# Later steps for the routing tail of the last items of attention, in a fused attention and mixture-of-experts kernel

## The chip, the cores and the metric

One Trainium2 chip, one core of it. The metric is device time in microseconds (us) of one execution; lower is better. The engines are TensorE (PE; its weight loads are PEld), VectorE (DVE), ScalarE (ACT), GpSimd (POOL) and SyncE (SP, which issues most DMAs).

## What is computed

The input is 8 sequences of 512 tokens with 256 features, fp32. All of it runs in one program:

```
x = hidden                                    # (8, 512, 256)
h = layernorm(x)
h = h + global_latent_attn(rmsnorm(h))        # causal, 16 heads of 16, 4 KV heads
h = h + local_gqa_attn(rmsnorm(h))            # causal window of 64
x = x + layernorm(h)                          # x1
f = layernorm(x)
top 2 of 8 experts by f @ gate_w, softmax of the two
out = sum over the two of weight * ((silu(f @ w1) * (f @ w3)) @ w2)
x = x + layernorm(out)
```

## The kernel before

**Items and halves.** Attention is 16 items: for each sequence b the global layer (0, b), and later the local layer (1, b). `ITEMS` (line 65) gives the order; items 12 to 15 are the local layers of sequences 4 to 7. The program walks over "halves" k = -2 to 16 (`HALVES`, line 69). Half k holds the scores and exponentials of item k; among them are placed the projections of item k + 2, the restacking of item k + 1, and the output projection of item k - 1. A half of a local item has 12 steps s, one score chunk and one exponential (`exp_chunk`, line 846) each; a step is written (k, s) here. TensorE makes the chunks in pairs at even steps (lines 786 to 788), into two score buffers, so chunk c waits for exponential c - 2 (line 652).

**The tail of a sequence.** When item (1, b) has its output, sequence b goes through a tail of 18 named pieces (`FLOW`, line 119): "load" (SP loads the input x into `Xres`, line 522), "stats0" (DVE sums and statistics, `tail_1`), "rstd0" (ACT root, `tail_rsqrt`, a logarithm at line 874 and an exponential at 876), "shift" (DVE, line 1105), "ff" (ACT scaling, line 950), "x1" (DVE add, line 1111), "stats1" (DVE), "store" (SP stores x1, line 543), "rstd1" (ACT root), "f" (DVE scaling, line 1120), "f_turn0/1" (PE transposes, line 754), "f_turned0/1" (copies by ACT, line 962, and DVE, line 1130), "logits" (PE, line 764), "picks" (DVE top 2, `tail_5`), "ranks" (PE, lines 775 and 777, and on ACT one small exponential, line 957, that waits for `weights_v` from picks), "slots" (DVE `tail_6`, then 8 scattering DMAs on POOL, line 608). `tail_flow(b)` (line 123) says at which (k, s) each piece stands.

**What sets the order.** Each engine's program is a fixed list written from these tables: `half(k)` of SP (line 513), POOL (591), PE (780), ACT (907) and DVE (1187). An engine runs its list in order; a wait in it holds all that is behind. Within one step ACT puts the exponential first, then the work of the items, then the pieces of the tail; DVE puts `normalise` (line 1070; transposes the attention output OP and divides it) first, then the low parts of the split (1068), the residual (1096), rope and `qk_norm` (1060), then the tail's pieces in the order stats0, shift, x1, stats1, f, f_turned1, picks, slots.

**Shared resources that the change touches.** Three PSUM banks PR go round in the order of a table (`bank_table`, line 149), computed from the same placements: moving a piece that uses one ("f_turn", "logits", "ranks") changes which work waits for which bank. `Xres` is single: the load for sequence b waits until x1 of b - 1 has landed in DRAM (`x1_out`, line 524) and until "f" of b - 1 is done (line 525), and SP issues nothing else meanwhile. Behind it stands `restack(k + 1)` (line 487), at step 2 of the short halves: it stores the split queries and keys of the next item to DRAM, and `load_stacks` (line 497) reads them back into `QS` and `KS`, one pair for each of four groups g. The scores of an item's group wait for these two loads (lines 649 and 650).

```
522                    for b in tails_at("load", k, s):
523                        if b > 0:
524                            sp.wait_ge(x1_out, b * 16)
525                            sp.wait_ge(f_ready, b)
...
528                    if s == at["split"][2] and 0 <= k + 1 < NK:
529                        if k >= 0:
530                            restack(k + 1)
```

**The end.** Half 16 has no exponentials; it holds the output of item 15 and the tails of sequences 6 and 7. "ff" of sequence b writes a buffer `Ff` that b - 2 used, so it waits for the scatters of b - 2 (lines 947 and 948). Then DVE makes the table of tiles, the pads are written, and the experts' part (`experts`, line 1228) loops over tiles of 256 rows.

Of the kernel before, what the change touches and what calls it, by code (L numbers as in the profile page):

```python
# [122 lines left out]
def tail_flow(b):  # L123

    k, n = 2 * b + 5, 2 * b + 6
    at = [(k, 0), (k, 7), (k, 8), (k, 9), (k, 10), (k, 12), (k, 13), (k, 14), (k, 14), (k, 15), (k, 17), (k, 17),
          (k, 18), (k, 18), (k, 19), (n, 0), (n + 1, 1), (n + 1, 3)]
    if b == 3:
        at[16:] = [(n + 1, 8), (n + 1, 9)]
    if b > 3:  # L130
        k, n = b + 9, b + 10
        at = [(k, 0), (k, 5), (k, 6), (k, 7), (k, 7), (k, 8), (k, 9), (k, 10), (k, 10), (k, 11), (n, 1), (n, 1),
              (n, 2), (n, 2), (n, 3), (n, 4), (n, 6), (n, 8)]
    if n == NK:
        at[5:] = [(k, 9), (k, 9), (k, 10), (k, 10), (k, 11), (n, 1), (n, 1), (n, 1), (n, 1), (n, 4), (n, 5), (n, 5),
                  (n, 6)]
    if k == NK:
        at = [(k, s) for s in (1, 4, 5, 5, 5, 6, 6, 7, 6, 7, 7, 7, 7, 7, 8, 8, 8, 9)]
    return dict(zip(FLOW, at))


TAILS = [tail_flow(b) for b in range(B)]


# [1622 lines left out]
```

## Time and profile before

| | us |
|---|---|
| median of 3 runs | 1290.88 |
| the runs | 1285.92 to 1292.92 |
| the profiled execution, its own time | 1293.29 |
| its span in the trace | 1291.5 |

| engine | busy us | share |
|---|---|---|
| PE | 1126.9 | 87% |
| DVE | 881.4 | 68% |
| ACT | 602.2 | 47% |
| POOL | 248.7 | 19% |

The exponentials, and so the halves 0 to 15, lie between 49 and 587 us. The experts' first matmul starts at 644.65 us and their last ends at about 1261 us. A share of busy time over the whole span mixes these two parts; what a placement inside attention is worth has to be read from the time just around it, engine by engine.

### The profile page before, as it was taken

How to read it: one execution, taken by the hardware profiler on the slowest of the kernel's cores; microseconds unless marked ns; L12 is line 12 of the kernel's file. 1: busy time of each engine (PE TensorE's matmuls, PEld its weight loads, DVE VectorE, ACT ScalarE, POOL GpSimd, SP SyncE). 2: the span in 40 equal slices, each digit the busy share in tenths (PEclk: the TensorE clock that was granted, in tenths of full speed). 3: DMA queues.
4: the chain of work that ended last, by engine and by line, in shares of the span. 5: the costliest groups of instructions: out<-in, count | busy, mean ns of one | idle time of the engine just before them, and what ended most of it. 6: DMA issues, size and time to landing. Idle time of an engine off the chain costs nothing. (4 is left out here: it accounts for less than half of the span.)

```text
span 1291.5 us, 30055 instructions
## 1 busy us (share of the span) xinstructions
PE 1126.9 (87%) x9302; PEld 946.3 (73%) x9302; DVE 881.4 (68%) x2511; ACT 602.2 (47%) x1196; POOL 248.7 (19%) x218
## 2 busy tenths in 40 slices
PE   4889999898989988775099999999999999999990
PEld 2455566565656566554099999999999999999990
DVE  6455567776776767556576776767677777767667
ACT  4667776766675766432222422424242423224226
POOL 3211111112131311224312111112211111221220
PEclk9899999999999999887599999999999999999995
DMA  8788668788686868846542424343342425234236
GB/s 273 173 193 179 166 164 193 181 181 219 164 213 151 214 151 194 228 119 201 157 137 49 106 38 98 58 103 61 73 92 26 122 41 124 34 63 101 35 85 211
DMA packets 147572, 173.42 MB, mean 134 GB/s; under 512 B 61032, under 2 KB 115560, under 8 KB 143336
## 3 DMA queue, kind: packets, MB, share of 16 engines
q1 hardware_dynamic: 130984, 148.15, 45.9%
q0 software_dynamic: 13440, 17.97, 8.1%
q10 hardware_dynamic: 3008, 5.79, 1.2%
q8 instruction: 46, 0.75, 0.3%
q14 instruction: 94, 0.77, 0.2%
HBM read 112.69 MB, written 59.16 MB: 133 GB/s over the span
## 5 line engine op out<-in xcount | busy, mean ns | idle before, releaser
L1446 PE MATMUL HB<-hx,hi 128*128 128x256 f32 x1152 | 322.7, 280 | 28.0 <-DVE lx L1596 28.0
L1446 PE MATMUL HB<-lx,hi 128*128 128x256 f32 x1152 | 322.1, 280 | 0.0
L1446 PE MATMUL HB<-hx,lo 128*128 128x256 f32 x1152 | 321.9, 279 | 0.0
L856 ACT ACTIVATE probs<-SC 128x1024 f32<-128x1024 f32 (+2 forms) x288 | 251.9, 904 | 145.0 <-PE SC L632 90.7
L1527 ACT ACTIVATE gate_s<-HB 128x256 f32<-128x256 f32 x288 | 107.7, 381 | 333.1 <-PE HB L1446 327.7
L1446 PEld LDWEIGHTS HB<-hx,hi 128*128 128x128 f32 x1152 | 218.7, 190 | 28.0 <-DVE lo L1576 28.0
L1416 POOL DMA_INDIRECT ys<-ysb,dest_u x72 | 117.7, 1634 | 522.3 <-ACT ysb L1511 486.9
L1446 PEld LDWEIGHTS HB<-lx,hi 128*128 128x128 f32 x1152 | 216.9, 188 | 0.0
L1446 PEld LDWEIGHTS HB<-hx,lo 128*128 128x128 f32 x1152 | 216.9, 188 | 0.0
L1628 DVE TENSOR_TENSOR prod<-gate_s,HB 128x256 f32<-128x256 f32 x288 | 120.8, 419 | 130.3 <-ACT gate_s L1527 86.3
L1456 PE MATMUL YB<-hi,hh 128*128 128x256 f32 x576 | 162.9, 283 | 7.6 <-DVE lh L1632 7.0
L1456 PE MATMUL YB<-hi,lh 128*128 128x256 f32 x576 | 159.9, 278 | 0.0
L1456 PE MATMUL YB<-lo,hh 128*128 128x256 f32 x576 | 159.9, 278 | 0.0
L632 PE MATMUL SC<-QS,KS 128*128 128x256 f32 x608 | 121.8, 319 | 33.8 <-ACT probs L856 17.3
L632 PEld LDWEIGHTS SC<-QS,KS 128*128 128x128 f32 x608 | 96.9, 200 | 63.7 <-issue 32.6
L699 PE MATMUL OP<-probs,VA 128*32 128x192 f32 (+4 forms) x2048 | 141.8, 397 | 0.0
L1632 DVE TENSOR_TENSOR lh<-prod,hh 128x256 fp32r<-128x256 f32 x288 | 122.5, 425 | 9.8
L597 POOL TENSOR_TENSOR R<-R,T 128x320 f32<-128x320 f32 x64 | 55.4, 865 | 350.7 <-DVE T L1050 350.7
L1078 DVE STREAM_TRANSPOSE turned<-OP 128x512 f32<-128x512 f32 x64 | 45.7, 714 | 107.4 <-PE OP L699 107.4
L1456 PEld LDWEIGHTS YB<-hi,hh 128*128 128x128 f32 x576 | 108.6, 189 | 11.8 <-DVE lh L1632 11.8
L1456 PEld LDWEIGHTS YB<-lo,hh 128*128 128x128 f32 x576 | 108.7, 189 | 0.0
L1456 PEld LDWEIGHTS YB<-hi,lh 128*128 128x128 f32 x576 | 108.1, 188 | 0.0
(160 smaller groups left out, 1615.1 us busy)
## 6 DMA issues: line engine op xcount, KB each, us to landing
QS<-q_stack SPq DMA_DIRECT2D x64, 512.0 KB, 10.6
KS<-k_stack SPq DMA_DIRECT2D x64, 384.0 KB, 8.7
raw<-in_w SPq DMA_DIRECT2D x96, 256.0 KB, 3.5
q_stack<-hl_q SPq DMA_DIRECT2D x64, 256.0 KB
xg<-xs SPq DMA_DIRECT2D x152, 64.0 KB, 2.0
k_stack<-hl_k SPq DMA_DIRECT2D x32, 256.0 KB
ys<-pads SPq DMA_DIRECT2D x1, 4352.0 KB, 16.3
Hs<-in_x SPq DMA_DIRECT2D x8, 512.0 KB, 9.9
```

The costliest lines, as they stand in the source:

```text
L597: nc.gpsimd.tensor_tensor(R[:, t, :], R[:, t, :], T2[:, t % 2, :], ALU.add).then_inc(rot_ready, 1)
L632: return mm(spread(out[:, at:at + 1], [[stride, HPG], [1, 64]]), KS[:, g, version, kt * P:(kt + 1) * P], spread(q, [[S, HPG], [1, 64]]), s ...
L699: last = mm(OP[32 * h:32 * h + 32, kt * P:kt * P + w], VA[k % VRING][:, kt, g, :], weights(k, g, kt, h), start=(kt == 0 and l == 0), stop= ...
L856: return nc.scalar.activation(spread(probs[:, 0, at:at + 1], dst), spread(SC[c % 2][:, 512 * bank:512 * bank + 1], src), ACT.Exp, scale=SCALE)
L1078: v.transpose(turned[:, :], OP[:, :]).then_inc(op_read, 1)
L1416: nc.gpsimd.indirect_dma_start(dram["ys"], bass.IndirectOffsetOnAxis(ap=dest_u[:, s, m:m + 1], axis=0), ys[:, s, m, :], None, compute_op=A ...
L1446: last = mm(out, w[:, a, c], x[:, s, a, :], start=(a == 0 and p == 0), stop=(a == DH - 1 and p == 2))
L1456: last = mm(YB[s][:, m, :], h[:, k, m * P:(m + 1) * P], w[:, f, :], start=(f == 0 and m == 0 and p == 0), stop=(f == FC - 1 and m == MT // ...
L1527: nc.scalar.activation(gate_s[:, k, :], HB[k][:, 0:MT], ACT.Silu).then_inc(silu_done, 1)
L1628: v.tensor_tensor(prod[:, k, :], gate_s[:, k, :], HB[k][:, MT:2 * MT], ALU.mult).then_inc(gated, 1)
L1632: v.tensor_tensor(lh[:, k, :], prod[:, k, :], hh[:, k, :].bitcast(F32), ALU.subtract).then_inc(h_lo, 1)
```

## The change

Four pieces of the tail of sequences 4, 5 and 6 (ff, x1, stats1 and rstd0, with others behind them) get later steps. Nothing is computed differently.

| piece | b = 4: before, after | b = 5: before, after | b = 6: before, after |
|---|---|---|---|
| stats0 | (13,5), same | (14,5), same | (15,5), same |
| rstd0 | (13,6), (13,7) | (14,6), (14,7) | (15,6), (15,7) |
| shift | (13,7), same | (14,7), same | (15,7), same |
| ff | (13,7), (13,9) | (14,7), (14,9) | (15,7), (15,8) |
| x1 | (13,8), (13,10) | (14,8), (14,10) | (15,9), same |
| stats1 | (13,9), (13,10) | (14,9), (14,10) | (15,9), same |
| store | (13,10), (13,11) | (14,10), (14,11) | (15,10), same |
| rstd1 | (13,10), (14,0) | (14,10), (15,0) | (15,10), same |
| f | (13,11), (14,1) | (14,11), (15,0) | (15,11), same |
| f_turn0, f_turn1 | (14,1), (14,3) | (15,1), (15,2) | same |
| f_turned0 | (14,2), (14,4) | (15,2), same | same |
| f_turned1 | (14,2), (14,4) | (15,2), (15,3) | same |
| logits | (14,3), (14,5) | (15,3), same | same |
| picks | (14,4), (14,6) | (15,4), same | same |
| ranks | (14,6), (14,8) | (15,6), same | same |
| slots | (14,8), (14,10) | (15,8), same | same |

"load" stays everywhere, and sequence 7 is as before.

```
@@ -129,10 +129,13 @@
         at[16:] = [(n + 1, 8), (n + 1, 9)]
     if b > 3:
         k, n = b + 9, b + 10
-        at = [(k, 0), (k, 5), (k, 6), (k, 7), (k, 7), (k, 8), (k, 9), (k, 10), (k, 10), (k, 11), (n, 1), (n, 1),
-              (n, 2), (n, 2), (n, 3), (n, 4), (n, 6), (n, 8)]
+        at = [(k, 0), (k, 5), (k, 7), (k, 7), (k, 9), (k, 10), (k, 10), (k, 11), (n, 0)]
+        if b == 4:
+            at += [(n, 1), (n, 3), (n, 3), (n, 4), (n, 4), (n, 5), (n, 6), (n, 8), (n, 10)]
+        else:
+            at += [(n, 0), (n, 2), (n, 2), (n, 2), (n, 3), (n, 3), (n, 4), (n, 6), (n, 8)]
     if n == NK:
-        at[5:] = [(k, 9), (k, 9), (k, 10), (k, 10), (k, 11), (n, 1), (n, 1), (n, 1), (n, 1), (n, 4), (n, 5), (n, 5),
+        at[4:] = [(k, 8), (k, 9), (k, 9), (k, 10), (k, 10), (k, 11), (n, 1), (n, 1), (n, 1), (n, 1), (n, 4), (n, 5), (n, 5),
                   (n, 6)]
     if k == NK:
         at = [(k, s) for s in (1, 4, 5, 5, 5, 6, 6, 7, 6, 7, 7, 7, 7, 7, 8, 8, 8, 9)]
```

## Rows read from the trace of the kernel before

**Rows 1.** Busy time by stretch (us): PE, PEld, DVE, ACT, POOL, clock, DMA share, GB/s
```profile
500.00:520.00 20.00, 14.13 (x143) 9.47 (x145) 15.92 (x53) 12.85 (x27) 5.11 (x6) 0.78 0.79 199
...
660.00:680.00 20.00, 20.00 (x175) 20.00 (x174) 13.50 (x39) 5.10 (x13) 3.57 (x2) 1.00 0.21 29
```

**Rows 2.** Timeline of ACT: start us, us, engine, line; idle before and what ended it
```profile
507.56 2.07 ACT L950 ACTIVATE Ff<-Hs,bias,rr 128x256 f32<-128x256 f32 x4 [2.99 <-DVE bias L1105]
...
515.84 0.30 ACT L874 ACTIVATE lnv<-mv,eps_ln 128x4 f32<-128x4 f32 x1 [2.36 <-DVE mv L988]
...
543.91 0.30 ACT L874 ACTIVATE lnv<-mv,eps_ln 128x4 f32<-128x4 f32 x1 [2.99 <-DVE mv L988]
...
553.21 0.30 ACT L874 ACTIVATE lnv<-mv,eps_ln 128x4 f32<-128x4 f32 x1 [2.48 <-DVE mv L988]
...
577.78 0.30 ACT L874 ACTIVATE lnv<-mv,eps_ln 128x4 f32<-128x4 f32 x1 [2.99 <-DVE mv L988]
...
598.90 2.07 ACT L950 ACTIVATE Ff<-Hs,bias,rr 128x256 f32<-128x256 f32 x4 [1.88 <-DMA xs<-Ff,slot_u]
```

**Rows 3.** Timeline of PE, halves 13 to 15
```profile
515.04 1.19 PE L632 MATMUL SC<-QS,KS 128*128 128x256 f32 x4 [0.75 <-issue]
...
521.43 1.50 PE L709 MATMUL PR<-const,R 128*64 128x128 f32 x12
525.11 1.22 PE L754 MATMUL PR<-const,Ff 128*128 128x128 f32 x8 [2.18 <-DVE hl_k L1068]
526.09 1.07 PE L632 MATMUL SC<-QS,KS 128*128 128x256 f32 x7
...
534.13 1.07 PE L632 MATMUL SC<-QS,KS 128*128 128x256 f32 x7
...
551.07 0.74 PE L632 MATMUL SC<-QS,KS 128*128 128x256 f32 x4
554.55 0.75 PE L632 MATMUL SC<-QS,KS 128*128 128x256 f32 x4 [2.75 <-ACT probs L856]
...
559.23 1.07 PE L632 MATMUL SC<-QS,KS 128*128 128x256 f32 x7
...
566.96 1.84 PE L632 MATMUL SC<-QS,KS 128*128 128x256 f32 x7
```

**Rows 4.** Timeline of DVE, in halves 13 and 14
```profile
512.23 1.72 DVE L1111 TENSOR_TENSOR Xres<-Xres,Ff 128x1024 f32<-128x1024 f32 x1
...
541.35 0.17 DVE L1145 TENSOR_TENSOR diff<-mx 128x4 f32<-128x4 f32 x1
```

**Rows 5.** Timeline of the DMAs that SP issues, around x1 of sequence 4
```profile
507.25 0.55 SPq L509 DMA_DIRECT2D QS<-q_stack  x1
...
510.71 0.51 SPq L509 DMA_DIRECT2D QS<-q_stack  x1
513.98 0.37 SPq L545 DMA_DIRECT2D x<-Xres  x1
...
525.17 0.38 SPq L526 DMA_DIRECT2D Xres<-in_x  x1
525.90 1.19 SPq L483 DMA_DIRECT2D k_stack<-hl_k  x2
...
539.63 0.55 SPq L509 DMA_DIRECT2D QS<-q_stack  x1
```

**Rows 6.** Landing (last number, us) of the QS and x1 issues at 507.25, 510.71, 513.98 and 539.63
```profile
QS<-q_stack SPq DMA_DIRECT2D x1, 512.0 KB, 7.7
...
QS<-q_stack SPq DMA_DIRECT2D x1, 512.0 KB, 12.6
...
x<-Xres SPq DMA_DIRECT2D x1, 512.0 KB, 11.2
...
QS<-q_stack SPq DMA_DIRECT2D x1, 512.0 KB, 8.0
```

**Rows 7.** Timeline of POOL: the first of sequence 3's eight scatters
```profile
518.05 0.98 POOL L608 DMA_INDIRECT xs<-Ff,slot_u  x1 [5.18 <-DVE slot_u L1185]
```

## The prediction

> **What bounds the kernel now.** I read the busy time by stretches first, to see where TensorE isn't the limit. In the experts' part it is busy all the time at full clock, 2.4 GHz [rows 1]; nothing placed in attention changes that part, it can only start earlier or later. In the last halves no engine is full: between 500 and 520 us TensorE has 14.1 of 20 us, DVE 15.9, ACT 12.9, and TensorE's granted clock is down to 0.78 on average, a mix of its two levels, 2.4 and 1.2 GHz [rows 1]. So these halves are bound by who waits for whom in fixed lists. The timeline of ACT comes next: it shows five idle times of 2.4 to 3.0 us in front of a root or a scaling of the tail, each ended by DVE [rows 2]. Exponentials stand behind these. The timeline of PE shows which of them it feels: the second chunk of item 15 at 554.55 waited 2.75 us for the exponential that the root at 553.21 held up [rows 2, 3]. Last I read SP's DMAs and their landings, since scores also need QS and KS. The first chunk of item 14 starts at 515.04, and the QS that it needs, issued at 507.25, landed 7.7 us later, at 514.95 [rows 3, 5, 6]: that start is held by a load and by nothing that the change moves. The QS of item 15's first group lands at 539.63 + 8.0 = 547.6, 3.4 us before its chunk starts at 551.07 [rows 3, 5, 6].
>
> **The change, part by part.** No instruction is added or removed.
>
> *Half 13.* rstd0 moves behind exponential 7 and ff behind exponential 9, so ACT doesn't stand still 2.99 us for the shift at 507.56, and with rstd1 in half 14 it saves the 2.36 us at 515.84 [rows 2]. The eleventh and twelfth exponentials would, by my walk through the timelines, be done by about 512. But item 14 can't begin before 514.95, so at its first chunk the gain is nothing. The cover is the load; if it were gone, about 4 us would come out.
>
> *Start of half 14.* The second chunk waits no more for the last exponential and comes about 1.2 us earlier. rstd1 at (14,0) now waits for stats1, which on DVE stands behind `normalise` and `qk_norm`: with x1 (1.72) and its statistics (the 3.6 us from x1 at 512.23 to the root at 515.84 are both together [rows 2, 4]) behind `qk_norm`, they end at about 517.5, so ACT waits a little there, in place of the wait at 515.84: no loss. The parts' transposes (521.43) come 1.3 us earlier, at about 520. Then comes the real gain: before, the transposes of f waited 2.18 us for a bank that a low part released, and the chunks 2 and 3 stood behind them, at 526.09 [rows 3]. f_turn is now at step 3, behind these chunks, so they follow the parts (1.5 us [rows 3]) at about 521.5: 4.6 us earlier. The output projection, f_turn (1.2 us) and the next pair follow; the logits no longer stand in front of chunks 4 and 5, which come at about 527.3 and not at 534.13 [rows 3], 6.8 us earlier, of which the logits' 2 us, with the wait for their copies, come back in front of chunks 6 and 7. I carry 3.5 us at step 6.
>
> *Middle of half 14.* rstd0 behind exponential 7 takes away the 2.99 us at 543.91 [rows 2]. What comes instead: picks is now at (14,6), behind a `normalise`, and the small exponential of "ranks" at (14,8) waits for it, with exponential 9 and ff queued behind, and PE's ranks with chunks 10 and 11. Picks' release, the difference at 541.35 [rows 4], has one more `normalise` in front of it now (an estimate of 2 us) in a half that runs 3 us earlier: ACT is held until 540.5 to 542.5, some 3 us. So of the 6 us that halves 13 and 14 would have earned, the last exponential of half 14 gets to about 546 to 547.5.
>
> *The start of item 15.* Here the DMA chain decides. SP's list holds: the store of x1 of sequence 4 at 513.98, landing 11.2 us later; the load of Xres, which waits for that landing and goes at 525.17; behind it the restack at 525.90; then the stacks' loads, the first QS at 539.63 [rows 5, 6]. The change moves each of these in no list but the store, by one step. x1 now comes behind `normalise` and `qk_norm` and ends at about 515.5 where it ended at 513.95 [rows 4], so the store is issued 1.5 us later. It stands in the queue behind a QS load issued at 510.71 that landed 12.6 us later, at 523.3 [rows 5, 6], so I expect it to land at about 525 as before; from both sides: 0 to 1.5 us later. The restack's other wait, the low part that PE waited for until 525.11 [rows 3], comes some 2 us earlier, but the restack stays behind the Xres load: no gain. So QS is in at 547.6, and item 15 starts then: 3.5 us earlier than 551.07, whatever ACT has saved.
>
> Here a rule speaks against the change. The 8 scatters of sequence 3 (POOL, first at 518.05 [rows 7]) come some 7 us earlier, as slots of sequence 3 at (13,9) no longer stands behind x1 and stats1 of sequence 4 on DVE; they run beside a DMA system with a share of 0.79 [rows 1]. The Trainium skill (DMA: Bandwidth & Descriptors, "Queues, rings and completion order") says that each DMA engine takes turns between the queues that have work for it; by that rule, the scatters take turns with the x1 store and it lands later, and what was taken is given back after 525, where fewer scatters are left. No row shows the size of it; the bound from rows is that store's own 11.2 us against the 7.7 of the next one, so up to 3.5 us [rows 6].
>
> *Half 15.* rstd1 (15,0) finds its statistics ready (x1 and stats1 stand in front of slots now), so the 2.75 us of PE at 554.55 go [rows 3]. From the second chunk to chunks 2 and 3 it was 4.7 us (554.55 to 559.23), with f_turn in between (1.2 us by its row in half 14); now 547.6 + 0.75 + 4.7 - 1.2 = 551.8, 7.4 us before 559.23 [rows 3]. There it gives some back: f_turn of sequence 5 is now behind these chunks and behind the output projection, whose input a `normalise` delivers at about 553.7; the copy of ACT at (15,2) holds exponential 3 until about 557, and the logits stand about 1 us later behind chunks 2 and 3 than they did, and in front of chunks 4 and 5. So these start at about 560.6, and not at 566.96 [rows 3]: **6.4 us earlier**. For sequence 6 the piece that decides is the scaling ff, which waits for the shift, which is on DVE behind the second `normalise`: same chain, so moving its root (2.99 us at 577.78 [rows 2]) pays nothing more: exponential 8 slips in, the rest is as before.
>
> *Behind it.* The scatters of sequence 5 follow slots at (15,8), 6.4 us earlier; ff of sequence 7 waits for their landing at 598.90 [rows 2], so it keeps the gain. From there to the first expert matmul no piece moves.
>
> **The sum.** 3.5 us at the start of item 15 (551.07 less 547.6), plus 2.7 us of the wait that goes (second chunk 3.48 us behind the first, now 0.75), plus 1.2 us of f_turn that no longer stands in front of chunks 2 and 3, makes 7.4; less 1.0 us (from both sides: 0 to 2) for f_turn and the logits in their new place = 6.4 us. The profiled execution's own time is 1293.29, its span 1291.5 with 1.8 around it: 1293.3 - 6.4 = 1286.9. It was 2.4 above the median of 1290.88, so against the median 1284.5.
>
> **The rivals.**
>
> *The cover is thinner (chance 0.2).* The stacks of item 15 land sooner, or TensorE keeps the higher clock, since it is idle for less: its weighted speed here is 0.78 of full [rows 1], and 5% of its 14 us in each of four such stretches is 2.8 us. For it: the restack's own data are ready 2 us earlier. Against it: SP's queue is held by the store. Without the gate the start of item 15 would be at about 546, gain 8; with the clock 9 to 11. Time: 1281.5.
>
> *The store of x1 lands later (chance 0.2).* The arbitration of the last part, with 1.5 us of later issue and the 3.5 us of bound above: gate at 550 to 552, so the gain at item 15 is about nothing and only the 2.75 us stay. Time: about 1288.
>
> *The waits only move (chance 0.08).* The new waits of ACT (for picks at (14,8), for f_turn at (15,2)) and of PE (for ranks) cost as much as the old ones. Each is 3 us by my walk, about the size of the ones removed. Time: 1290.9.
>
> *Slower (chance 0.07).* One mechanism: SP stands in front of the Xres load while the restack of item 15 is ready. If x1 of sequence 4 slips far behind on DVE (behind `normalise`, which waits for PE, and `qk_norm`, which waits for ACT), the store goes at, say, 523 and lands at 534; the restack follows, QS lands at 556.5, and item 15 starts 5.4 us later than before, less the 2.75 us: 2.7 us slower, 1293.6. It decides from a landing of the store at about 531.5 (525.2 + 6.4), and 0.5% are passed only from a landing at 538. For it: two waits in front of x1 that weren't there. Against it: both are over by 514.5 in my walk.
>
> **How the numbers follow.** My forecast has 0.45. A measurement of this kernel tells about 0.5% from no change, that is 6.45 us: 1284.4 and 1297.3. The forecast stands on that line, so I halve it: 0.22 of it and the first rival make faster 0.42; the other 0.23, the later store 0.2, the moved waits 0.08 and most of the slower rival 0.02 make same 0.53; slower 0.05. The range goes from the thin cover's 1280.5 (most of its 9 to 11 us) up to the unchanged case, 1291.5.
>
> **What would show it.** Right: in the profile after, ACT has no idle time over 1 us in front of a tail root in halves 13 to 15, but one in front of the small exponential of ranks in half 14; the first chunk of item 14 still starts near 515; chunks 2 and 3 of item 14 stand before f_turn at 521 to 522; the Xres load goes near 525 with the restack behind it; the first chunk of item 15 starts at 547 to 548, exactly when QS has landed; the first expert matmul starts near 638.3 where it was 644.65; the experts' part has the same length. Wrong: an Xres load later than 527 (later store); item 15 starting later than its QS has landed (waits only moved); an experts' part that isn't of the same length, since I take it as fixed.

## The result

| | median us | ratio to before | 95% interval |
|---|---|---|---|
| before | 1291.61 (17 runs) | | |
| changed | 1283.31 (17 runs) | 0.9938 | 0.9925 to 0.9952 |

The change makes the kernel 0.6% faster, some 8 us (interval 6.2 to 9.7). The forecast was 1284.5, a gain of 6.4 us. The prediction put the smallest change that can be told from none at 0.5%, 6.45 us: the forecast lies just inside it and the measured gain just outside. The profiled execution of the changed kernel has a span of 1278.2 us, 13.3 less than the one of before. That difference overstates the change: 3.8 us of it are there before the first piece that moved. From the first expert matmul to the end of the span both traces have 646.8 us, so nothing of it is in the experts' part. So I put both traces on one clock that starts where SP issues the first QS load of item 13, an issue that the change leaves alone: 477.17 us before, 473.39 after. "Rel" below is the time since that issue. "Chunks 2, 3" is the pair of score chunks made at step 2, and so on.

| rel us | before | after | earlier by |
|---|---|---|---|
| first chunk of item 14 | 37.87 | 38.15 | -0.3 |
| chunks 2, 3 of item 14 | 48.92 | 43.78 | 5.1 |
| chunks 6, 7 of item 14 | 61.88 | 55.41 | 6.5 |
| first chunk of item 15 | 73.90 | 71.65 | 2.3 |
| chunks 2, 3 of item 15 | 82.06 | 76.33 | 5.7 |
| chunks 4, 5 of item 15 | 89.79 | 84.29 | 5.5 |
| chunks 6, 7 of item 15 | 95.74 | 87.62 | 8.1 |
| first expert matmul | 167.48 | 158.05 | 9.4 |

The timeline of PE after, the lines that answer to [rows 3] (start us, us, what; idle before and what ended it):

```profile
511.54 2.05 PE L635 MATMUL SC<-QS,KS 128*128 128x256 f32 x8 [5.86 <-DMA QS<-q_stack]
...
515.91 1.50 PE L712 MATMUL PR<-const,R 128*64 128x128 f32 x12
517.17 1.07 PE L635 MATMUL SC<-QS,KS 128*128 128x256 f32 x7
...
519.15 1.99 PE L723 MATMUL PR<-WO,OT 128*128 128x256 f32 x8
520.98 1.19 PE L757 MATMUL PR<-const,Ff 128*128 128x128 f32 x8
521.92 1.06 PE L635 MATMUL SC<-QS,KS 128*128 128x256 f32 x7
...
545.04 2.05 PE L635 MATMUL SC<-QS,KS 128*128 128x256 f32 x8 [5.21 <-DMA QS<-q_stack]
...
549.72 1.10 PE L635 MATMUL SC<-QS,KS 128*128 128x256 f32 x7
...
557.68 1.07 PE L635 MATMUL SC<-QS,KS 128*128 128x256 f32 x7
```

Both items now start the moment their first QS has landed; TensorE waited 5.86 and 5.21 us for it. In [rows 3] the first chunk of item 14 started 0.1 us behind the landing with less idle time, and that of item 15 3.4 us behind it. What halves 13 and 14 saved beyond these two landings is in these two waits. In half 14 the order is the one foreseen: chunks 2 and 3 directly behind the parts' transposes, then the output projection, f_turn and chunks 4 and 5.

The timeline of ACT after, answering to [rows 2]:

```profile
504.20 2.08 ACT L953 ACTIVATE Ff<-Hs,bias,rr 128x256 f32<-128x256 f32 x4
...
513.87 0.30 ACT L877 ACTIVATE lnv<-mv,eps_ln 128x4 f32<-128x4 f32 x1
...
531.71 0.30 ACT L877 ACTIVATE lnv<-mv,eps_ln 128x4 f32<-128x4 f32 x1
...
536.82 0.21 ACT L960 ACTIVATE expd<-diff 128x4 f32<-128x4 f32 x1 [2.29 <-DVE diff L1148]
...
547.19 0.29 ACT L877 ACTIVATE lnv<-mv,eps_ln 128x4 f32<-128x4 f32 x1
...
565.87 0.30 ACT L877 ACTIVATE lnv<-mv,eps_ln 128x4 f32<-128x4 f32 x1 [1.25 <-DVE mv L991]
...
586.51 2.07 ACT L953 ACTIVATE Ff<-Hs,bias,rr 128x256 f32<-128x256 f32 x4 [0.23 <-DVE bias L1108]
```

The waits of 2.99, 2.36, 2.99 and 2.48 us are gone; the new one in front of the small exponential of ranks is 2.29 us. The root of sequence 6 still waits 1.25 us (2.99 before).

### The profile page after: what moved, and what is told of

It is laid out like the page before. It is cut to its first block, busy times and chain, and to the rows that moved or that the text cites. A ratio compares the mean times of both kernels' runs of the same rounds, so it can differ in the third digit from the quotient of the medians.

```text
span 1278.2 us, 30055 instructions
## 1 busy us (share of the span) xinstructions
PE 1117.3 (87%) x9302; PEld 941.7 (74%) x9302; DVE 881.3 (69%) x2511; ACT 601.8 (47%) x1196; POOL 249.2 (19%) x218
## 3 DMA queue, kind: packets, MB, share of 16 engines
q1 hardware_dynamic: 130984, 148.15, 46.1%
## 4 chain that ended last, share of the span: by engine, by line
PE 42%; DVE 6%; issue 1%; ACT 1%; DVEq 0%; ACTq 0%; SPq 0%; DMA 0%
PE HB L1449 28%; PE YB L1459 14%; DVE lo L1579 2%; DVE prod L1631 1%; DVE cst L1660 1%; DVE hh L1633 1%; DVE lh L1635 1%; DVE got L1652 1%; ACT hi L1491 1%; ACT got L1549 0%; DVEq L1333 0%; DVE cmv L1664 0%; ACT gate_s L1530 0%; ACTq L1333 0%; DMA xm<-xs 0%
## 5 line engine op out<-in xcount | busy, mean ns | idle before, releaser
L1459 PEld LDWEIGHTS YB<-hi,hh 128*128 128x128 f32 x576 | 108.6, 189 | 11.7 <-DVE lh L1635 11.7
## 6 DMA issues: line engine op xcount, KB each, us to landing
QS<-q_stack SPq DMA_DIRECT2D x64, 512.0 KB, 10.8
```

What stands on the lines that cost most here:

```text
L1459: last = mm(YB[s][:, m, :], h[:, k, m * P:(m + 1) * P], w[:, f, :], start=(f == 0 and m == 0 and p == 0), stop=(f == FC - 1 and m == MT // ...
```

## Experiments

All ran beside the kernel before; "rel" is as above. The ratio is to before.

| run | ratio (95%) | first chunk of item 15, rel | first expert matmul, rel |
|---|---|---|---|
| sequence 4 alone | 0.9941 (0.9921 to 0.9961) | 70.48 | 160.47 |
| sequence 5 alone | 0.9945 (0.9926 to 0.9965) | 71.94 | 159.11 |
| sequence 6 alone | 1.0003 (0.9985 to 1.0020) | 75.45 | 168.01 |
| changed, Xres at (14,3) | 0.9952 (0.9935 to 0.9968) | 71.76 | 159.88 |
| sequence 4, f_turn to slots | 0.9951 (0.9935 to 0.9968) | 72.22 | 162.52 |
| sequence 4, rstd0 to f | 0.9994 (0.9976 to 1.0011) | 72.55 | 161.10 |
| changed, slots of 3 at (13,11) | 0.9947 (0.9927 to 0.9967) | 71.93 | 160.23 |
| changed, Xres at (14,3) and cut | one execution, no ratio | 67.73 | 154.76 |
| changed, fill at both starts | 0.9942 (0.9919 to 0.9964) | 70.21 | 157.39 |
| changed, fill in half 16 | 0.9934 (0.9909 to 0.9958) | 70.37 | 155.75 |
| changed, both fills | 0.9926 (0.9904 to 0.9948) | 70.45 | 155.89 |
| changed, Xres at (14,5) | 0.9976 (0.9961 to 0.9991) | 68.96 | 160.37 |

A warning on the last two columns: they are one execution each. The sixth run's trace has the experts 6.4 us earlier than the trace of before, and its 12 timed runs say 1.0 +- 0.2%. So gains are taken from ratios, and from traces only places inside halves 14 and 15. These places vary too. "Fill in half 16" is the changed kernel's program up to that half, and has item 15 at 70.37 where the changed kernel has 71.65; "sequence 6 alone" is the program of before up to (15,6), and has 75.45 for 73.90. A difference under about 1.5 us at the start of item 15 says nothing by itself.

**One sequence at a time.** The three edits are the table rows of one sequence each, for instance

```
-        at = [(13, 0), (13, 5), (13, 6), (13, 7), (13, 7), (13, 8), (13, 9), (13, 10), (13, 10), (13, 11), (14, 1), ...]
+        at = [(13, 0), (13, 5), (13, 7), (13, 7), (13, 9), (13, 10), (13, 10), (13, 11), (14, 0), (14, 1), (14, 3), ...]
```

for b = 4 only.

> Only sequence 4 has the new steps; 5 and 6 stand as in the kernel before. Theory 1 (what counts are the chunks' starts behind the two loads of QS): chunks 2 and 3 of item 14 come 4 to 5 us earlier, but item 15 can't start before its QS has landed, and the waits of ACT for the root and scaling of sequence 5 in half 14 are still there; gain 2 to 4 us, ratio to before about 0.9977. Theory 2 (each wait of ACT that goes pays its own length, 2.99 + 2.36 us in half 13): gain 5 us, ratio 0.996, and the first chunk of item 14 is earlier against the landing of its QS.

> Only sequence 5 has the new steps. Theory 1: the gain of the whole change sits here, as item 15 needs only to be ready when its QS lands, and half 14 with its two waits for sequence 5 gone is ready within 1.5 us of that; gain 5 to 7 us, ratio 0.995. The first chunk of item 15 starts at the landing of its QS or up to 1.5 us later. Theory 2: the waits in front of the roots, 2.99 and 2.48 us, go: 5.5 us, but less the new wait of ACT for the transposes of f at (15,2), 3 us: gain 2.5 us, ratio 0.998.

> Only the root and the scaling ff of sequence 6 stand one step later. Theory 1: ff waits for the shift, and this for normalise on DVE, as before; nothing gained, ratio 1.000 within 0.001 (at most 1 us from TensorE's chunks 9 to 11). Theory 2: 2.99 us in front of the root go, ratio 0.998.

Measured: 0.9941, 0.9945 and 1.0003. So sequence 4 alone gives 7.6 us, sequence 5 alone 7.1, sequence 6 nothing; the sum is 14.7 and the whole change gives 8.0. Sequence 6 is as theory 1 had it. Sequence 5 alone gained what theory 1 had, at the top of its range, but not quite as it had it: the first chunk of item 15 starts 2.0 us behind the landing of its QS (541.73 + 7.0) and not at most 1.5, and it waits for an exponential:

```profile
550.77 1.39 PE L632 MATMUL SC<-QS,KS 128*128 128x256 f32 x8 [1.71 <-ACT probs L856]
```

Sequence 4 alone gained at least twice what I expected. The reason is in half 15 of that run, from PE's timeline:

```profile
544.78 2.02 PE L632 MATMUL SC<-QS,KS 128*128 128x256 f32 x7 [2.42 <-ACT probs L856]
...
548.59 2.04 PE L632 MATMUL SC<-QS,KS 128*128 128x256 f32 x8 [0.57 <-issue]
```

TensorE's wait for ACT in half 14 is still there (2.42 us; ACT itself stands 5.14 us there, waiting for the shift of sequence 5), but that place is 1.9 us earlier (rel 66.67, before 68.59), and the half ends before item 15's QS has landed, at 541.25 + 7.3 = 548.55. And all 8 matmuls of the first two chunks run in one go: the 2.75 us of [rows 3] between first and second chunk are gone, though sequence 5's root wasn't moved: it is over before QS lands (its x1 was stored at 545.33, the root ran at 547.19). So the two gains are to a large part the same gain. With sequence 4's edit item 15 starts at the landing, with sequence 5's 2.0 us behind it, and in both its first two chunks run in one go. At chunks 4 and 5 of item 15 the three traces are together: 84.44 (sequence 4), 83.84 (sequence 5), 84.29 (both and sequence 6), where before has 89.79. I had counted the wait as removed by sequence 5's edit alone.

**The two halves of sequence 4's edit.** Of its 18 pieces, first only f_turn to slots later, then only rstd0 to f.

> Of sequence 4 only the pieces from f_turn on stand later, at (14,3) to (14,10); its root, scaling, x1 and the rest of half 13 stand as before, and so do sequences 5 and 6. Theory 1 (the gain of sequence 4 is that chunks 2 and 3, and 4 and 5, of item 14 no longer stand behind its transposes and logits): chunks 2 and 3 still some 3 us earlier behind the first chunk than before, gain 4 to 6 us, ratio 0.996. Theory 2 (the gain comes from the waits of ACT in half 13): ratio 1.000.

> The complement: of sequence 4 the pieces of half 13, rstd0 to f, stand later, and f_turn to slots stand as before, as do sequences 5 and 6. Theory 1: the waits of ACT in half 13 are hidden by the landing of item 14's QS, which holds its first chunk; f at (14,1) makes the transposes of f wait as long as before or longer, so chunks 2 and 3 come as late as before; gain 0 to 1.5 us, ratio 0.9995. Theory 2: 5 us, ratio 0.996.

Measured: 0.9951 and 0.9994. With f_turn to slots later alone, chunks 2 and 3 come 7.24 us behind the first chunk of item 14, where it was 11.05 before and 5.63 after. With rstd0 to f later alone they come 9.93 us behind. Three lines of PE in that run show why the two waits removed in half 13 pay next to nothing:

```profile
518.57 2.05 PE L632 MATMUL SC<-QS,KS 128*128 128x256 f32 x8 [5.89 <-DMA QS<-q_stack]
...
527.65 1.09 PE L754 MATMUL PR<-const,Ff 128*128 128x128 f32 x8 [3.45 <-DVE Ff L1120]
528.50 1.67 PE L632 MATMUL SC<-QS,KS 128*128 128x256 f32 x7
```

The saved time turned into 5.89 us of waiting for QS, and f_turn, still at step 1, now waits 3.45 us for f itself with the chunks behind it. Theory 1 holds on both sides by the ratios: 6.3 of the 8 us (interval 4.1 to 8.4) are to be had by moving PE's transposes and logits behind the score chunks. The moves of half 13 give 0.8 us (interval -1.4 to 3.1). That isn't shown to be zero: that run's trace has chunks 4 and 5 of item 15 at 87.30, 2.5 us earlier than before.

**What holds the start of item 15.** My prediction had it that SP's wait in front of the Xres load holds the restack. The edit is the first entry of sequence 5's row.

```
-            5: [(14, 0), (14, 5), ...
+            5: [(14, 3), (14, 5), ...
```

> The changed kernel, with one placement more: SP's load of Xres for sequence 5 stands at (14,3), behind the restack of item 15, and not at (14,0) in front of it. Theory 1 (SP's wait for the landing of x1 of sequence 4 holds the restack): the restack starts with the low part, some 4 us earlier, QS lands at about 541 where it was 545.0, the first chunk of item 15 comes 3.5 to 4.5 us earlier, and so do the experts; ratio to before 0.991. Theory 2 (the DMA engines are the limit between 500 and 530 us, so an earlier restack only takes turns with the stacks of item 14): QS lands at most 1 us earlier, ratio 0.9935 as the changed kernel.

Measured: 0.9952, and the first chunk at 71.76, where the changed kernel has 71.65. The queue did what was asked: the restack went at 46.1 and not 50.1, the first QS was issued at 60.87 and not 63.90. But that QS took longer to land; the first line is from the changed kernel's DMA issues, the second from this run's:

```profile
QS<-q_stack SPq DMA_DIRECT2D x1, 512.0 KB, 7.7
```

```profile
QS<-q_stack SPq DMA_DIRECT2D x1, 512.0 KB, 10.8
```

3.0 us earlier out, 3.1 us longer on the way. SP's wait held the issue, and in its new place the load took back what that gave. The next run takes the suspected cost away: at the same place the load is cut to 8 numbers for each partition, so the kernel leaves out most of sequence 5's input, and its x1 is computed from stale data.

```
+                        nt, nd = (1, 8) if b == 5 else (TT, D)
-                        sp.dma_start(Xres[:, :, :], ...
+                        sp.dma_start(Xres[:, 0:nt, 0:nd], ...
```

> The changed kernel with the load of Xres for sequence 5 behind the restack, as in the run before with that placement, and cut to 8 numbers of each partition: 512 KB less to move, so sequence 5's x1 is wrong and its tokens can go to other experts; only the time up to the first expert matmul is compared. Theory 1 (DMA engines are the limit: what was moved behind the restack stood in front of the stacks' loads and took their turns): the first QS of item 15, issued 3 us earlier, now also lands 2.5 to 3 us earlier, about 68.5 to 69 us behind the first QS issue of item 13, where it was 71.6, and item 15 starts then. Theory 2 (the rate of these loads is set by something else, as by the 3 loads that are issued together): it lands at 71 or later.

Measured: item 15 starts at 67.73, 4 us earlier than with the whole load in that place. From PE's timelines, with the load and without it:

```profile
546.42 1.83 PE L632 MATMUL SC<-QS,KS 128*128 128x256 f32 x7 [5.24 <-DMA QS<-q_stack]
```

```profile
545.97 1.22 PE L633 MATMUL SC<-QS,KS 128*128 128x256 f32 x8 [1.54 <-DMA QS<-q_stack]
```

So a load between the restack's stores and that QS costs its bytes: theory 1 for this placement. It doesn't say yet what holds the changed kernel, whose load stands in front of the restack. The last run of this kind puts the whole load behind that QS, at (14,5), and leaves nothing out.

> The changed kernel with SP's load of Xres for sequence 5 at (14,5), behind the loads of KS and QS for item 15's first group; nothing is left out. Theory 1 (the DMA engines are the limit ahead of item 15, and 512 KB in front of its first QS cost some 3 to 4 us): the first QS of item 15 lands and its first chunk starts about 68 us behind the first QS issue of item 13, as in the run with the cut load, where the changed kernel has 71.6; x1 of sequence 5 then waits for Xres, which gives 1 to 2 us back; 1 to 3 us gained over the changed kernel, ratio to before 0.992. Theory 2: x1 of sequence 5, with the root that holds ACT's second exponential of item 15 behind it, comes so late that all is given back or more: ratio 0.994 to 0.996, with ACT idle for 2 us or more in front of the root at (15,0).

Measured: item 15 starts at 68.96, as theory 1 had it, and the ratio is 0.9976, slower than the changed kernel, more so than theory 2 had it. DVE's timeline of this run and ACT's show where it went:

```profile
547.12 1.23 DVE L1111 TENSOR_TENSOR Xres<-Xres,Ff 128x1024 f32<-128x1024 f32 x1 [3.43 <-DMA Xres<-in_x]
```

```profile
550.23 0.30 ACT L874 ACTIVATE lnv<-mv,eps_ln 128x4 f32<-128x4 f32 x1 [3.48 <-DVE mv L988]
```

x1 waits for its input, the root at (15,0) for x1, and exponential 1 of item 15 for the root. The 2.7 us at the start cost more than that further on: chunks 4 and 5 of item 15 are at 86.38, 2.1 us behind the changed kernel's. (The ratios are 4.9 us apart, the experts in the two traces 2.3.)

Side by side, SP's rows of the changed kernel, of the load at (14,3) and of the load at (14,5) answer the question of this part better than any one run:

```profile
522.79 0.38 SPq L529 DMA_DIRECT2D Xres<-in_x  x1
523.53 1.18 SPq L486 DMA_DIRECT2D k_stack<-hl_k  x2
...
537.29 0.55 SPq L512 DMA_DIRECT2D QS<-q_stack  x1
```

```profile
520.74 1.19 SPq L483 DMA_DIRECT2D k_stack<-hl_k  x2
...
525.65 4.41 SPq L526 DMA_DIRECT2D Xres<-in_x  x1
...
535.53 0.55 SPq L509 DMA_DIRECT2D QS<-q_stack  x1
```

```profile
520.96 1.19 SPq L483 DMA_DIRECT2D k_stack<-hl_k  x2
...
536.72 0.55 SPq L509 DMA_DIRECT2D QS<-q_stack  x1
537.36 0.53 SPq L526 DMA_DIRECT2D Xres<-in_x  x1
```

| | restack, rel | first QS of item 15 issued, rel | us to land |
|---|---|---|---|
| changed | 50.14 | 63.90 | 7.7 |
| fill in half 16 (same program up to there) | 50.91 | 63.02 | 7.3 |
| Xres at (14,3) | 46.08 | 60.87 | 10.8 |
| Xres at (14,3) and cut | 45.56 | 60.62 | 7.0 |
| Xres at (14,5) | 45.43 | 61.19 | 7.7 |

In the changed kernel that QS lands as fast as with the load behind it; what is late there is its issue, by 2.7 us against the last row, and the restack in front of it, by 4.7. SP stands there until x1 has landed, at 512.01 + 10.8 = 522.8; f of sequence 4, for which it waits too, is done 2 us before that. The issue varies: the four traces with the load in its old place and the scatters early (these two and the two with a fill in front of items 14 and 15) have it at 62.55 to 63.90, the three with the load moved at 60.62 to 61.19. The DMA engines aren't full there either, as its stretches show (columns as in [rows 1]; the last but one is the DMA share):

```profile
528.00:530.00 2.00, 2.00 (x15) 2.00 (x15) 0.61 (x5) 0.12 (x1) 0.00 (x0) 0.75 0.53 196
...
534.00:536.00 2.00, 1.13 (x21) 0.57 (x20) 1.86 (x9) 0.53 (x2) 0.00 (x0) 1.00 0.25 96
```

So in the changed kernel the start of item 15 is held by what stands in front of the restack in SP's list, the wait for x1 and the load, as the prediction had it; with the load behind that QS item 15 starts at 68.96, where those four traces have 70.21 to 71.65. How these 1.3 to 2.7 us divide between SP's wait and the 512 KB of the load isn't shown: no run cuts the load and keeps the wait.

**Do the earlier scatters push back the store of x1?** Sequence 3's slots from (13,9) to (13,11).

> The changed kernel with slots of sequence 3 at (13,11) and not (13,9): its 8 scatters are issued some 7 us later, as in the kernel before, and x1 of sequence 4 has 2 us of other work less in front of it on DVE. Theory 1 (the scatters take turns with the stacks' loads and with the store of x1): QS of item 14 lands up to 1 us earlier, x1 of sequence 4 lands 1 to 3 us earlier, item 15 starts 1 to 2 us earlier; ratio to before 0.9925. Theory 2 (the scatters don't matter to the other queue): only the 1 us by which x1 is ready earlier shows, and the time is as the changed kernel's, 0.994.

Measured: 0.9947. The scatters start at 41.6 (changed kernel 34.5). QS of item 14 lands no earlier: its first chunk is at 38.29 (38.15). The store of x1 is issued 1.07 us earlier (37.55, was 38.62) and lands in 10.5 us. That is no sign of turns taken from it: with the scatters early it landed in 10.8, 10.9 and 11.7 us (the changed kernel and the two with one fill), and with the scatters late, in the kernel before, in 11.2. The restack starts 1.2 us earlier (48.9, was 50.1), beside the last scatters, yet the first QS of item 15 is issued at 65.0 (63.90), and item 15 starts at 71.93 (71.65): what was won before the restack is lost behind it. Whether the scatters took it there is not shown. Theory 2 has the time right. Of theory 1, x1 of sequence 4 does land 1.4 us earlier, but 1.1 of that is its issue, and nothing of it reaches item 15.

**Is the low clock behind the two waits a cost?** In the changed kernel's first wait the granted clock falls. These are its stretches (us; PE, PEld, DVE, ACT, POOL busy; granted clock; DMA share; GB/s):

```profile
504.00:508.00 4.00, 1.57 (x22) 0.89 (x20) 3.72 (x18) 3.97 (x9) 0.96 (x2) 1.00 0.83 202
508.00:512.00 4.00, 0.46 (x2) 0.49 (x3) 3.91 (x8) 0.50 (x2) 3.39 (x3) 0.56 1.06 216
512.00:516.00 4.00, 4.00 (x45) 2.69 (x45) 1.78 (x8) 2.44 (x4) 3.09 (x4) 0.58 1.03 228
516.00:520.00 4.00, 4.00 (x43) 3.31 (x44) 3.77 (x8) 3.27 (x6) 2.52 (x3) 1.00 1.04 342
```

TensorE had stood idle from 505.7 to 511.5; the clock went from its high level (1.00, 2.4 GHz) to the low one (0.50, 1.2 GHz) and was back at about 515. Three kernels fill waits with matmuls that nobody reads: one ahead of the first chunks of items 14 and 15, one in half 16, and one in both places.

```
+                if i == 0 and g == 0 and k in (14, 15):
+                    pe.wait_ge(exped, c - 1)
+                    fill(SC[c % 2], 18)
...
+                    if k == NK and s in (5, 7):
+                        pe.wait_ge(exped, CHUNK0[NK])
+                        fill(SC[0], 16 if s == 5 else 24)
```

> The changed kernel, and TensorE runs 18 extra bf16 matmuls of 512 columns (about 4 us at the high clock, 8 at the low) into a score buffer that is free, in the time in which it waits for the QS of items 14 and 15. Theory A (the two waits for the stacks cost twice: after each the granted clock is 0.50 for some 5 us, and chunks and products then run at half the rate): the granted clock stays at 1.00 behind both waits, 1 to 3 us gained over the changed kernel, ratio to before 0.9920. Theory B (behind these waits other engines set the pace, so the low clock is hidden): ratio 0.994 as the changed kernel's.

> The changed kernel, with 16 and 24 such matmuls in half 16, ahead of ranks of sequence 6 and ahead of f_turn of sequence 7, where TensorE waits for DVE. Theory A (at the end every piece stands in one chain, and the low clock makes f_turn of sequence 7 take 1.97 and its logits 3.55 us where those of sequence 6 took 1.09 and 1.85): 2 to 2.6 us gained, ratio to before 0.9918. Theory B (the chain of scatters on POOL sets the end): nothing gained, 0.994.

> Both of these. Theory A: 3 to 5 us over the changed kernel, ratio to before 0.990. Theory B: 0.994.

Measured: 0.9942, 0.9934 and 0.9926, against the changed kernel's 0.9938; with these intervals none is told from it. The fill did hold the clock behind item 14's start:

```profile
506.00:510.00 4.00, 2.10 (x24) 1.34 (x25) 3.72 (x18) 3.97 (x10) 1.21 (x2) 1.00 0.88 206
510.00:514.00 4.00, 3.72 (x20) 1.84 (x18) 3.90 (x9) 0.25 (x1) 3.39 (x3) 1.00 1.02 207
514.00:518.00 4.00, 4.00 (x58) 3.31 (x57) 3.23 (x12) 3.38 (x7) 3.08 (x4) 1.00 1.03 234
518.00:536.00 18.00, 14.23 (x158) 10.99 (x156) 12.42 (x45) 8.29 (x17) 2.46 (x3) 1.00 0.77 235
```

Chunks 2 and 3 follow 3.88 us behind the first and not 5.63, so the low clock did cost 1.75 us there, which is in front of the next landing: the time is as theory B had it. In half 16 the fill brought f_turn of sequence 7 from 1.97 to 1.09 us. Its logits went from 3.55 to 2.44 with both fills, but only to 3.48 with this fill alone, where the clock was low again when they ran. The first scatters of sequences 6 and 7 start 12.10 us apart in the changed kernel, 11.08 with this fill and 10.41 with both, and eight scatters of 0.96 + 0.30 us take 10.1: after 1.7 us gained, POOL leaves 0.3 more, less than the 2 to 2.6 of theory A. A gain of 1 to 1.7 us is smaller than these intervals can show. No version is shown to be faster than the changed kernel.

## Why the prediction was right, and where not

- **Half 13 pays nothing, as QS of item 14 holds it.** Right: the first chunk of item 14 moved by -0.3 us, and the moves of half 13 alone gave 0.9994 (0.9976 to 1.0011).
- **Chunks 2 and 3 of item 14 come 4.6 us earlier through f_turn.** Right: 5.1, and f_turn to slots alone gives 0.9951. I carried 3.5 us at step 6; it was 6.5: chunks 4 and 5 came 8.4 us earlier (rel 48.53, before 56.96) and not 6.8, and the logits took back 2.0.
- **A new wait for picks, some 3 us.** Right in place; 2.29 us.
- **Item 15 starts when its QS lands, 3.5 us earlier.** Right that it starts then (idle until "DMA QS"). The size was 2.3 us in this pair of traces, as QS was issued 1.4 us later (63.90, before 62.46): the store of x1 was issued 1.8 us later, and the Xres load went 1.4 us later. I had 1.5 for the issue and took the landing as unchanged, with 0 to 1.5 as its bounds, so this lies at the edge of them; and the start varies by up to 1.5 us between traces.
- **SP's list is the cover.** Right, and near in size: "without the gate" I had item 15 start 1.6 us earlier (546 for 547.6), and with the load at (14,5) it starts 1.3 to 2.7 us earlier. The 3.5 to 4.5 us that I expected of the load at (14,3) were wrong, as that left out the second cover just behind: the load between restack and QS cost 3 us in landing. Put behind QS, it cost x1 3.43 us of waiting.
- **The arbitration, up to 3.5 us.** Not found: the store landed in 10.5 us with the scatters put back and in 10.8 to 11.7 without, but in 11.2 in the kernel before. The Trainium skill (DMA: Bandwidth & Descriptors, "Queues, rings and completion order") says that each DMA engine takes turns between the queues it has work for; no run here shows a cost of that for the store that stands out of this spread.
- **Half 15: 6.4 us at chunks 4 and 5.** 5.5 us. That the wait of 2.75 us goes was right, that sequence 5's edit is needed for it was wrong: it goes with sequence 4's alone.
- **Sequence 6 pays nothing.** Right: 1.0003.
- **The signs.** One failed: ACT has waits over 1 us in front of two roots of sequence 6 in half 15 (1.25 and 1.40 us). The experts' part has the same length, as taken. On the clock of before (3.8 us added) the Xres load went at 526.6 (near 525 foreseen, 527 a sign of being wrong), item 15 started at 548.8 (547 to 548), and the first expert matmul at 635.2 (638.3).
- **Behind it nothing changes.** Too low, by the profiled executions at least: 5.5 us at chunks 4 and 5 become 9.4 at the experts. From chunks 4, 5 to 6, 7 of item 15 it took 5.95 us before and 3.33 after; before, the granted clock was low there:

```profile
564.00:568.00 4.00, 3.37 (x21) 3.40 (x22) 0.53 (x1) 0.00 (x0) 0.00 (x0) 0.73 0.01 4
568.00:572.00 4.00, 4.00 (x25) 2.79 (x25) 1.39 (x3) 1.79 (x3) 0.00 (x0) 0.50 0.00 0
```

 and after it was high:

```profile
560.00:568.00 8.00, 6.68 (x95) 5.16 (x94) 7.26 (x37) 3.63 (x8) 0.00 (x0) 1.00 0.02 6
```

 The rest is the wait of 1.88 us for sequence 5's scatters [rows 2], now 0.23 us and for DVE. How much of the 2.6 us of clock belongs to the change stays open. The kernels whose half 15 is as before up to these chunks have these two pairs 5.5 (sequence 4 alone), 6.2 (sequence 6 alone), 5.5 and 3.3 us apart (the two halves of sequence 4), those with the changed half 15 between 3.3 and 5.0. So the short distance comes with either code, though more often with the new one. That the time (8.0 us) came so near the forecast (6.4) is in part luck: at chunks 4 and 5 the traces are 5.5 us apart and not 6.4, and behind them come up to 3.9 us that no term of the sum had.

## What to carry to other kernels

When two engines' programs are fixed lists, find the transfers that restart them: gains in front of a landing stop there, gains from different edits in front of the same landing don't add, and an edit that pays must be behind it or shorten it. To know what holds a landing, compare issue and duration, in the kernel that you ask about too: a load that is issued 3 us earlier and takes 3 us longer has met a second cover, which doesn't clear the first. Put short dependent work (transposes, logits) behind the matmuls that feed the busiest chain. And before you read a difference of 1 or 2 us out of two traces, look at two traces of the same program.

## What the runs showed of the hardware

The same 512 KB load took 7.7 us and 10.8 us to land, by what stood in front of it (7.0 when that was cut away). The granted clock level over one stretch of half 15 differs between kernels whose code for it is the same: 1.00 and 3.3 us for the stretch in one, 0.50 in part or all of it and 5.5 to 6.2 us in three others. From the end of that stretch to the first expert matmul these four take 70.4 to 70.7 us, so the 2 to 3 us are carried on; a single trace can't price an edit of a few us here. Extra matmuls in idle time held the high level in front of item 14 (18 of 512 columns, in about 4 us), and the time they gave was taken by the next wait.
